# A decoder layer's routed experts: order of the experts and places of the weight subtractions

**Profile.** One profiled execution on the slowest core, in us unless ns is written; L12 is line 12 of the kernel. 1 busy time (PEld: TensorE's weight loads), 2 busy tenths in 40 slices (PEclk: granted clock), 3 DMA queues, 4 the chain that ended last, 5 costly groups with the idle time before them and its releaser, 6 DMA issues.

```text
span 1417.0 us, 23908 instructions
## 1 busy us (share of the span) xinstructions
PE 1302.9 (92%) x7287; PEld 971.0 (69%) x7295; DVE 859.7 (61%) x1458; ACT 428.9 (30%) x639; POOL 394.2 (28%) x492
## 2 busy tenths in 40 slices
PE   7998898978999899979999899999999999999991
PEld 3554455534554455458888788899999999898991
DVE  2443687578776877698757887434443344647434
ACT  1123134411442243523220012223232233535323
POOL 1022002400151003300010492343444344443442
PEclk9898999999999999989999999999999999999996
DMA  8351334206222434420010140644654455669647
GB/s 288 93 142 46 121 88 138 89 5 203 75 75 74 130 79 120 160 68 31 31 60 30 45 153 31 198 78 80 144 137 78 83 141 137 182 165 292 133 95 261
DMA packets 89218, 162.22 MB, mean 114 GB/s; under 512 B 8480, under 2 KB 29472, under 8 KB 89072
## 3 DMA queue, kind: packets, MB, share of 16 engines
q1 hardware_dynamic: 72640, 121.83, 27.7%
q0 software_dynamic: 16448, 38.81, 14.2%
HBM read 112.11 MB, written 48.50 MB: 113 GB/s over the span
## 4 chain that ended last, share of the span: by engine, by line
PE 69%; DVE 13%; issue 7%; DMA 6%; ACT 3%; POOL 1%; SPq 0%; DVEq 0%; ACTq 0%; POOLq 0%
PE psR L1167 12%; PE psUA L1067 12%; PE psUB L1067 11%; PE psY L1074 8%; DMA sx_d<-yg,dst_i 4%; PE psR L1074 4%; PE psOT L1288 4%; PE psR L1257 4%; PE psST L1271 3%; PE psTX L1050 2%; PE psTH L1083 2%; PE psR L1181 2%; DVE nm L1718 1%; PE psR L1259 1%; DVE xs L1634 1%
## 5 line engine op out<-in xcount | busy, mean ns | idle before, releaser
L1067 PE MATMUL psUA<-w_s,xgT 128*128 (+1 forms) x1260 | 234.8, 336 | 9.4 <-DVE xgT L1515 5.1
L1067 PE MATMUL psUB<-w_s,xgT 128*128 (+1 forms) x1260 | 220.7, 324 | 0.0
L1067 PEld LDWEIGHTS psUA<-w_s,xgT 128*128 128x128 f32 x1260 | 205.8, 192 | 15.6 <-issue 5.4
L1067 PEld LDWEIGHTS psUB<-w_s,xgT 128*128 128x128 f32 x1260 | 207.0, 190 | 0.0
L874 POOL DMA_INDIRECT sx_d<-yg,dst_i x72 | 115.9, 1609 | 268.8 <-ACT yg L957 205.3
L919 ACT ACTIVATE silg<-psUA 128x352 f32<-128x352 f32 x105 | 48.7, 464 | 399.0 <-PE psUB L1067 399.0
L1074 PE MATMUL psY<-w_s,hgT 128*128 (+3 forms) x612 | 159.1, 403 | 0.0
L835 POOL TENSOR_SCALAR_AFFINE_SELECT pT<-pT 128x128 f32<-128x128 f32 (+1 forms) x192 | 61.5, 337 | 307.2 <-ACT pT L997 306.9
L1524 DVE SCALAR_TENSOR_TENSOR hg<-silg,cws,psUB 128x352 f32<-128x352 f32 x73 | 42.4, 580 | 170.3 <-ACT silg L919 170.3
L1718 DVE TENSOR_REDUCE nm<-psR 128x1 f32<-128x128 f32 (+3 forms) x256 | 113.4, 486 | 44.7 <-PE psR L1259 40.8
L1074 PEld LDWEIGHTS psY<-w_s,hgT 128*128 128x128 f32 (+1 forms) x612 | 110.5, 188 | 22.1
(11 more groups left out here) (246 smaller groups left out, 1920.6 us busy)
## 6 DMA issues: line engine op xcount, KB each, us to landing
room<-in_L_ffn_w_dram SPq DMA_DIRECT2D x32, 704.0 KB, 6.1
scr_d<-qhl SPq DMA_DIRECT2D x32, 512.0 KB, 3.8
qst<-scr_d SPq DMA_DIRECT2D x48, 256.0 KB, 4.0
kst<-scr_d SPq DMA_DIRECT2D x48, 256.0 KB, 6.0
room<-in_L_ffn_w_dram SPq DMA_DIRECT2D x16, 512.0 KB, 6.3
xt<-in_x_dram SPq DMA_DIRECT2D x4, 1024.0 KB, 7.6
xr<-in_x_dram SPq DMA_DIRECT2D x4, 1024.0 KB, 5.2
breg<-in_fside_BxS2xS_dram SPq DMA_DIRECT2D x4, 1024.0 KB, 8.3
```

The costliest lines, as they stand in the source:

```text
L1067: mm = pe.matmul(t[:, 0:F], xgT[:, par, a_, c * P:(c + 1) * P], w[:, buf, b_, c, :], start=(c == 0 and n == 0), stop=(c == C - 1 and n == ...
```

**Old kernel.**

| what | value |
|---|---|
| median of 3 runs | 1420.31 us (1411.0 to 1420.84) |
| profiled execution | 1418.7 us, span 1417.0 us |
| TensorE matmul busy | 1302.9 us (92%) |
| VectorE busy | 859.7 us (61%) |
| ScalarE busy | 428.9 us (30%) |
| GpSimd busy | 394.2 us (28%) |
| chain that ended last | PE 69%, DVE 13%, issue 7%, DMA 6%, ACT 3% |

**Reference program.**

```python
scores = sigmoid(xf @ gate_w.T)          # (T, 16)
...                                      # best 2 of 4 groups, best 4 experts in them, weights cw
h = silu(einsum('td,edh->teh', xf, w1)) * einsum('td,edh->teh', xf, w3)
y = einsum('teh,ehd,te->td', h, w2, cw)
z = silu(xf @ sw1) * (xf @ sw3) @ sw2
out = layernorm(x + (y + z))
```

**Patch.** The experts are ranked by their count of tokens, and taken as largest, smallest, second largest, second smallest and so on. VectorE subtracts w1 ahead of the gating product, w3 behind the next tile's x and w2 behind the transposed product; one semaphore for w1 and w3 becomes two, and TensorE waits for w3 between the two up products. ScalarE copies w2 ahead of the evacuation of the tile before. VectorE loads the first tile's registers earlier, and it makes the owner list and the first fills at other places between the shared tiles.

```diff
@@ shared tiles
-            at_ = (0, 1, 2, 2, 3, 3, 4, 4, 5, 5, 6, 6, 7, 7, 8, 8)[i_]
+            at_ = (1, 1, 2, 2, 3, 3, 4, 4, 5, 5, 6, 6, 7, 7, 8, 8)[i_]
@@ SyncE, expert
-                sp.wait_ge(s_wlo, ups)
+                sp.wait_ge(s_w1lo, downs)
+                sp.wait_ge(s_w3lo, downs)
@@ ScalarE, one
-                if not is_first(j):
-                    evacuate(j - 1, 1 - par)
-                if is_first(j):
-                    act.wait_ge(s_dn, NH)
-                if_first(act, facts, split, DOWN)
+
+                act.wait_ge(s_dn, j + NH)
+                if_first(act, facts, split, DOWN)
+                if not is_first(j):
+                    evacuate(j - 1, 1 - par)
                 return after
...
             def evacuate(j, par):
-                act.wait_ge(s_dn, j + (NH + 1))
@@ TensorE
-            def up(par, buf):
+            def up(par, buf, both=None):
                 for t, w in ((psUA, w1_s), (psUB, w3_s)):
+                    if both is not None and w is w3_s:
+                        pe.wait_ge(s_w3lo, both)
...
-                pe.wait_ge(s_wlo, regs[0] * 2)
+                pe.wait_ge(s_w1lo, regs[0])
                 pe.wait_ge(s_xe, j + (NT + 1))
-                up(par, bass.ds(regs[1], 1))
+                up(par, bass.ds(regs[1], 1), regs[0])
@@ VectorE, sizes
-                link(dve.tensor_scalar(turn[:, :], offs[:, NT, :], 0.0, None, ALU.is_gt))
-                link(dve.tensor_tensor(same, inner(turn[:, :]), outer(turn[:, :]), ALU.is_equal))
+                cnt = offs[:, NT, :]
+                link(dve.tensor_tensor(same, inner(cnt), outer(cnt), ALU.is_equal))
                 link(dve.tensor_tensor(same, same, tri16[:, :, :], ALU.mult))
-                link(dve.tensor_tensor(more, inner(turn[:, :]), outer(turn[:, :]), ALU.is_gt))
+                link(dve.tensor_tensor(more, inner(cnt), outer(cnt), ALU.is_gt))
@@ VectorE, order
+                link(dve.tensor_scalar(turn[:, :], offs[:, NT, :], 0.0, None, ALU.is_gt))
...
-                link(dve.tensor_copy(turn[:, :], bysize[:, :]))
+                link(dve.tensor_scalar(turn[:, :], bysize[:, :], -2.0, live[:, 1:2], ALU.mult, ALU.add))
+                link(dve.scalar_tensor_tensor(out=turn[:, :], in0=bysize[:, :], scalar=2.0, in1=turn[:, :], op0=ALU.mult, op1=ALU.min))
+                link(dve.scalar_tensor_tensor(out=bysize[:, :], in0=bysize[:, :], scalar=live[:, 0:1], in1=bysize[:, :],
+                                              op0=ALU.is_ge, op1=ALU.mult))
+                link(dve.tensor_tensor(turn[:, :], turn[:, :], bysize[:, :], ALU.max))
 
                 link(dve.tensor_tensor(same, outer(turn[:, :]), inner(turn[:, :]), ALU.is_gt))
+
+            def owner_list():
+
+                inner, outer, same, more = ordered()
                 link(dve.tensor_tensor(more, inner(turn[:, :]), jrow[:, 0:E, :].to_broadcast([P, E, E]), ALU.is_equal))
                 link(dve.tensor_tensor(more, more, inner(jrow[:, 0:E, 0]), ALU.mult))
                 link(dve.tensor_reduce(who_f[:, 0:E], more, AX.X, ALU.add))
                 link(dve.tensor_scalar(who_f[:, E:2 * E], jrow[:, 0:E, 0], 1.0, live[:, 2:3], ALU.add, ALU.min))
-                link(dve.tensor_scalar(who_f[:, 2 * E:3 * E], who_f[:, E:2 * E], 2.0, None, ALU.mult))
                 dve.tensor_copy(who_i[:, :], who_f[0:1, :]).then_inc(s_who, 1)
...
                 elif (n, s) == (MERGED + 2, 0):
-                    filled(0)
+                    owner_list()
@@ VectorE, half and one
+                if is_last(n, NT) and s == SH - 1:
+                    first_facts.append(tile_facts(dve, 0))
                 turned(SH * n + s)
...
-                if_first(dve, facts, split, UP)
+                if_first(dve, facts, split, UP[0:1])
                 weighted(j)
                 if not is_last(j, RT):
                     low_x(j + (NT + 1), 1 - par)
                 if is_first(j):
                     summed(NT - 1, 1 - par)
+                if_first(dve, facts, split, UP[1:2])
                 after = tile_facts(dve, j + 1) if j + 1 < RT else None
                 turned(j + NH)
                 if_first(dve, facts, split, DOWN)
...
-            tiles(dve, one, tile_facts(dve, 0))
+            tiles(dve, one, first_facts[0])
```

More of the change, by code:

```diff
@@ L464, in decoder_layer @@
         total_f = se("total_f", [P, 1])
-        who_f = se("who_f", [P, 3 * E])
-        who_i = se("who_i", [1, 3 * E], I32)
+        who_f = se("who_f", [P, 2 * E])
+        who_i = se("who_i", [1, 2 * E], I32)
         stW = ctx.enter_context(ExitStack())
@@ L497, in decoder_layer @@
         s_cc = sem("s_cc")
-        NLOW, NPLACE = 47, 53
+        NLOW, NPLACE = 45, 51
         assert NT % FG == 0
@@ L514, in decoder_layer @@
         s_whi = sem("s_whi")
-        s_wlo = sem("s_wlo")
+        s_w1lo = sem("s_w1lo")
+        s_w3lo = sem("s_w3lo")
         s_w2lo = sem("s_w2lo")
@@ L634, in expert @@
                 downs = sp.value_load(who_i[0:1, E + q:E + q + 1], min_val=1, max_val=E + SH)
-                ups = sp.value_load(who_i[0:1, 2 * E + q:2 * E + q + 1], min_val=2, max_val=2 * (E + SH))
-                sp.wait_ge(s_wlo, ups)
+                sp.wait_ge(s_w1lo, downs)
+                sp.wait_ge(s_w3lo, downs)
                 sp.wait_ge(s_wup, 32 * (q + SH))
@@ L1099, in half @@
                     if n == 0:
-                        pe.wait_ge(s_wlo, 2 * (s + 1))
+                        pe.wait_ge(s_w1lo, s + 1)
+                        pe.wait_ge(s_w3lo, s + 1)
                     if not (is_first(n) and s == 0):
@@ L1344, in split @@
                     apart(dve)
-                    dve.tensor_tensor(lo, raw, hi.bitcast(F32), ALU.subtract).then_inc(s_wlo if n in UP else s_w2lo, 1)
+                    dve.tensor_tensor(lo, raw, hi.bitcast(F32), ALU.subtract).then_inc((s_w1lo, s_w3lo, s_w2lo)[n], 1)
             def totals():
@@ L1498, in between @@
                     stage()
-                if (n, s) != (MERGED + 2, 0):
-                    for m in FILLS.get((n, s), []):
-                        filled(m)
+                for m in FILLS.get((n, s), []):
+                    filled(m)
             def behind_gate(n, s):
@@ L1508, in behind_gate @@
                 elif (n, s) == (MERGED + 2, 0):
-                    filled(0)
+                    owner_list()
                 elif (n, s) == (NT - 1, 0):
                     firsts()
+            first_facts = []
             def low_x(n, par):
```

**Forecast.** TensorE was taken to set the routed stage's pace, so only its idle stretches could be won. 1420 - 7 - 2.5 - 2 + 1 gave about 1409.5, leaned down to 1408 us; range 1397 to 1417.

**Outcome.** Run time went down by 1.1%.

| kernel | time, us | ratio to the kernel before (95% interval) |
|---|---|---|
| before | 1420.31 (1411.0 to 1425.74, 5 executions) | 1 |
| changed, first comparison | 1401.63 (1400.44 to 1411.78, 5 executions) | 0.9889 (0.9861 to 0.9916) |
| changed, second comparison | 1404.99 (1401.04 to 1408.99) beside 1418.33 | 0.9917 (0.9896 to 0.9937) |

The change makes the kernel about 1% faster. The changed kernel's two traces have spans of 1410.0 and 1399.2 us; 7.6 us of that difference lies ahead of the last routing step, in code that the change does not touch and at a granted clock of 0.89 against 0.95 over the first 175 us, so from here on the stretches behind that step are compared.

What follows compares the result with a forecast made beforehand.

Steps and rivals of the forecast that it cites:

- Runs of first tiles: Routed tiles, 1220 to 1240 and 1272 to 1340 us: 6 of 7.7 us lost come back, 1 us from single first tiles.
- Two subtractions ahead of the gating product before, one after: Where first tiles meet: two VectorE up-weight subtractions of 1.67 us each delay the gating product; after the change only one.
- The start of the routed tiles: 870 to 895 us: TensorE idles 1.7 us, low clock costs 1.7 us; w3 and register loads leave: 2 to 3 us back.
- VectorE's chain of small operations: Around 770 to 870 us: TensorE idles 3.6 us behind it; owner list leaves, new small operations enter: 2 us back.
- The unbroken tile of 6.73 us: Routed stage: TensorE sets the pace, 40 instructions a tile in 6.73 us without gap, so only idle stretches can be won.
- Calmer scatters: Routed tiles: calmer scatters may help more than counted, so the forecast leans from about 1409.5 down to 1408 us.
- The costs: One more TensorE wait inside each of 73 tiles, and w2's copy ahead of the evacuation feeding the scatters: 0 to 2 us.
- The strongest way to the other side: Five or six large-small expert pairs each slow their scatters by 5.2 us: 30 us against 7.7, time about 1437 us.

Runs made afterwards that it cites:

- second comparison: The changed kernel run once more, unedited, beside the kernel before on one chip, for a second trace: 1404.99 us beside 1418.33, ratio 0.9917.

**Why the prediction was right or wrong.**

The main cause of the gain is the place of w3's subtraction on VectorE, under the new order of the experts. With w3 put back ahead of the gating product (VectorE's product for which the transposes and w2 wait), and all else of the change kept, the ratio to the kernel before was 0.9973 (0.9957 to 0.9989), where the whole change had 0.9889 and 0.9917 in two comparisons. In what follows the loss is the time that 70 routed tiles take beyond 70 tiles in which TensorE never waits: it was 4.1 and 4.6 us in the two traces of the changed kernel and rose to 14.4 us.

- *The forecast time* was 1408 us, with 1397 to 1417 as its range; 1401.63 us was measured. It foretold 12.3 us of gain; the two ratios give 11.8 and 15.8 us (0.0083 of 1418.33 and 0.0111 of 1420.31). That the sum came out about right is in part luck: the start of the routed tiles, counted with 2.5 us, gave little or nothing, and a shorter tile, not counted at all, gave 3.0 us.
- *Runs of first tiles: 7 us back.* The first tile of an expert carries the splitting of the next expert's weights, and where such tiles follow one another TensorE waits for VectorE. The mechanism was right, the size a little high: the loss went from 9.3 to 4.1 and 4.6 us, 5 us back. The prediction put the order and the places into one term, and the two do not add up. With the old places and the new order the loss was 12.1 us, more than before; with the old order and the new places it was 7.1 us. So each alone is worth 2.2 us at best, and the order pays 2.5 to 3 us only once the places have made a pair of first tiles cheap: each pair lost 1.9 to 2.3 us without the places, and with them 0.4 to 0.6 us in five of six pairs and 1.6 us in the sixth of one trace, 0.4 to 1.2 us in the other.
- *Two subtractions ahead of the gating product before, one after* was not quite so. In the second tile of a pair w2 of the tile before is still to be done, so three stood there before, 4.83 us, and two after, 3.36 us.
- *The start of the routed tiles: 2 to 3 us back*, since w3 and the register loads leave VectorE's path there, failed. From the last shared w2 product to the second routed one it took 17.0 us before, and 18.1 and 16.4 us after. VectorE's sum of the last shared tile did start sooner, 2.6 us behind that product instead of 4.1, but TensorE then waited for a gather of rows that this sum releases. The chain that ended last in the changed kernel (start us, duration us, what):

```profile
887.43 0.69 DVE yg L1553
888.16 0.72 issue
888.88 5.34 DMA xg<-x_d,src_i
894.27 1.09 PE psTX L1050 x4
895.36 3.24 PE psY L1076 x9
```

  The sum, then a gather of 5.34 us, then the transposes that need it; the w2 product behind that wait took 3.24 us instead of 2.09, at a granted clock of 0.50 from 895 to 897 us. In the second trace the gather took 5.18 us, the granted clock stayed at 1.00 and the w2 product took 2.10 us. The new place of w3 has a part in this: its subtraction now runs right behind the sum, while GpSimd issues the gather. GpSimd's instruction for it, in the changed kernel and then with w3 alone put back (start us, us, engine, line, operation, count, idle before):

```profile
888.88 1.79 POOL L862 DMA_INDIRECT xg<-x_d,src_i  x1 [13.50 <-DVE yg L1553]
885.00 0.94 POOL L862 DMA_INDIRECT xg<-x_d,src_i  x1 [15.03 <-DVE yg L1553]
```

  With w3 back in front the sum came later but the gather took 3.35 us, and the whole start 16.1 us. The time that VectorE gave up had turned into a wait for the gather.
- *VectorE's chain of small operations: 2 us back* held in size. From the reduction that ends the routing to the last but one shared w2 product it took 124.2 us before, and 121.7 and 120.2 us after. Only part of it is the idle time that the prediction counted: from 770 to 870 us TensorE idled 3.6 us before and 2.5 us after, in both traces; its granted clock there was 0.97 before and 1.00 after. No run took this part of the change alone.
- *The unbroken tile of 6.73 us* was taken as fixed, and that step failed: it fell to 6.69 us, 3.0 us over 70 tiles. With the owner list at its old width the tile took 6.73 us again; the ratio, 0.9936 instead of 0.9917, does not separate the two. The prediction had passed over two lines of the change, not among those printed, that only make a list shorter and thereby move what is allotted behind it.
- *Calmer scatters*, the reason to lean a little lower, did not come. From issue to landing the longest of the 72 scatters took 9.5 us before, and 9.3 and 9.8 us after; 11 of them took over 6.5 us before, 13 in each trace after. GpSimd's waits ahead of a scatter, from 830 us on, in the kernel before and then in the changed one (engine, what, in total us, times, longest us):

```profile
POOL sx_d L874 <- ACT yg L957: 205.3, 57, 4.5
POOL sx_d L874 <- DMA sx_d<-yg,dst_i: 63.5, 15, 6.2
```

```profile
POOL sx_d L875 <- DMA sx_d<-yg,dst_i: 140.8, 39, 6.5
POOL sx_d L875 <- ACT yg L957: 122.7, 32, 6.2
```

  The two waits add up to 268.8 us before and 263.5 us after; what differs is that the scatter before it, and not the evacuation, is now more often the last to end. TensorE lost less all the same.
- *The costs, 0 to 2 us.* TensorE's extra wait in each tile does not show: with the old width of the list and that wait, a tile took 6.73 us as before. ScalarE's copy of w2 ahead of the evacuation does: with the evacuation put first again the loss was 3.0 us and the ratio 0.9908, so that part of the change gives back 1.1 to 1.6 us in the traces; the times do not separate it. The stretch behind the last w2 product grew from 33.3 to 34.7 and 34.2 us, which no run takes apart.
- *The strongest way to the other side*, pairs that each hold the tiles up, is real where w3 stays in front: the six pairs then made up nearly all of losses of 12.1 and 14.4 us. That they lost little here is due to the place of w3.

Added up from the reduction that ends the routing to the end, the first trace gives 8.3 us (654.0 against 662.3 us): 2.5 us of VectorE's small operations and 8.2 us of the 70 tiles, 3.0 of them by the shorter tile, less 1.1 us at the start and 1.3 us at the end. The second gives 11.5 us (650.7). That is close to the 11.8 us of its comparison, although the execution traced there, 1401.04 us, is the fastest of its five. What the first comparison gives beyond these sums, 4 to 7.5 us, is not settled; it lies ahead of the routing step or in the spread between executions.

**What to carry to other kernels.**

Where an engine serves a pipeline and prepares the next data as well, put each piece of preparation behind the result that another engine waits for next, count how many pieces meet there in the worst tile, not in the usual one, and look at what the piece runs beside in its new place. A reordering that spreads such tiles can cost time until a single one is cheap: time the two apart. When a change alters a size in the table of buffers, compare an unbroken stretch before and after, since addresses alone can move the rate.

**What the runs showed of the hardware that was not expected.**

The rate of TensorE depends on where the tiles lie: with 16 words less in each of two lists allotted ahead of the split weights, twelve products with w1 take 1.91 us instead of 1.94 and nine with w2 2.08 instead of 2.11, at a granted clock of 1.00 in both, while those with w3 stay at 1.92 us. Six traces at the new addresses show 6.69 us a tile, both at the old ones 6.73 us. Why was not tried.

After 1.56 us of idle in one pair, with w3 put back ahead of the gating product, TensorE took 3.75 us for twelve products that take 2.16 us in an unbroken row; the granted clock was 1.00 up to then and 0.50 from 1313 to 1315 us, the lower of its two levels, 1.2 and 2.4 GHz. In the kernel before, 1.51 us of idle at the start of the routed tiles were followed by the same, 3.73 us. In the second trace of the changed kernel the clock stayed at 1.00 after 2.22 us of idle, so the length of one wait alone does not tell whether it falls. The Trainium skill, "TensorE: Matmul & The Clock Gate", section "What's actually happening", says that the engine's clock has two levels, 1.2 GHz after idleness and 2.4 GHz after activity. These traces agree with the levels: the stretches of 1 us between the two changes show 0.50.

A scatter with addition took 4.8 to 4.9 us in the middle, all at equal size. In the first trace of the changed kernel the 56 scatters with no weight load under way took at most 5.6 us, the 16 others 8.1 us in the middle and up to 9.3 us; the longest of all, with the order undone, took 10.45 us.

GpSimd's instruction that issues a gather takes longer beside one of VectorE's weight subtractions. In the first trace of the changed kernel, from the start of the routed tiles on, the 59 that met none took at most 1.00 us, and the 9 that overlapped one by more than 0.3 us took 1.79 us in the middle and up to 2.25 us.
